# A temporal shift moved from GpSimd to a matmul, and a routing stage moved into the norm stage ahead of it

**Trace summary.** The page is one execution under the profiler, slowest core; times in us unless marked ns, Lnnn a source line. Parts: engine busy times, 40 slices in busy tenths (PEclk is TensorE's granted clock), DMA queues, the critical chain, the costliest instruction groups (busy, mean ns, idle before and its releaser), DMA issues. The chain is left out here.

```text
span 2480.7 us, 38639 instructions
## 1 busy us (share of the span) xinstructions
PE 2083.1 (84%) x10920; PEld 1044.9 (42%) x10920; DVE 1455.7 (59%) x3131; ACT 1330.8 (54%) x2445; POOL 1017.9 (41%) x1050
## 2 busy tenths in 40 slices
PE   8878456673999990599999989999889999649996
PEld 3432233342333330255555533333277888513332
DVE  6762578986444440266666634444368788617888
ACT  6650343342555550377777745555456666437885
POOL 3330321221766667211111177777356666302222
PEclk9988787685999995699999999999899999869998
DMA  6654433334444541455555424454001111123332
GB/s 199 211 141 106 105 96 84 93 89 123 106 112 114 124 111 39 110 141 140 138 140 141 128 58 91 91 109 104 21 23 38 38 37 37 38 61 98 113 109 71
DMA packets 171119, 243.56 MB, mean 98 GB/s; under 512 B 55907, under 2 KB 141892, under 8 KB 167812
## 3 DMA queue, kind: packets, MB, share of 16 engines
q1 hardware_dynamic: 148100, 209.66, 32.8%
q0 software_dynamic: 22912, 32.61, 5.2%
HBM read 157.91 MB, written 77.82 MB: 95 GB/s over the span
## 5 line engine op out<-in xcount | busy, mean ns | idle before, releaser
L1241 ACT ACTIVATE hidden<-hidden_psum,b 128x896 f32<-128x896 f32 x384 | 365.9, 1003 | 302.9 <-PE hidden_psum L1113 301.5
L1113 PE MATMUL hidden_psum<-tokens,w 64*128 64x448 f32 x1536 | 344.5, 568 | 29.6 <-PEq L841 29.2
L1295 DVE SCALAR_TENSOR_TENSOR weighted<-y_psum,b,w_bc 128x448 f32<-128x448 f32 x192 | 131.2, 683 | 386.9 <-PE y_psum L1128 386.9
L169 PE MATMUL ln_xc<-X,centre 128*128 128x448 f32 (+1 forms) x448 | 238.4, 618 | 114.1 <-DVE X L695 95.1
L1128 PE MATMUL y_psum<-hidden,w 128*64 128x448 f32 x1536 | 331.8, 554 | 0.0
L1254 ACT ACTIVATE hidden<-hidden_psum,block_weights 128x256 f32<-128x256 f32 x560 | 219.7, 474 | 178.4 <-PE hidden_psum L1177 178.3
L1026 POOL DMA_INDIRECT scr_sorted<-moved_rows,position x256 | 252.8, 988 | 77.6 <-issue 73.1
L1044 POOL DMA_INDIRECT moved_rows<-scr_sorted_out,position x256 | 248.3, 970 | 79.9 <-issue 77.7
L209 ACT ACTIVATE ln_r<-ln_var,eps 128x448 f32<-128x448 f32 x224 | 142.1, 634 | 248.3 <-PE ln_var L194 125.9
L1113 PEld LDWEIGHTS hidden_psum<-tokens,w 64*128 64x128 f32 x1536 | 133.6, 188 | 212.9 <-issue 107.9
L1036 POOL DMA_DIRECT2D scr_sorted_out<-block_rows_out x140 | 75.5, 539 | 345.2 <-DVE block_rows_out L1327 339.0
(11 more groups left out here) (200 smaller groups left out, 3436.3 us busy)
## 6 DMA issues: line engine op xcount, KB each, us to landing
w_bc<-scr_wtok SPq DMA_DIRECT2D x48, 896.0 KB
block_weights<-in_pair_w SPq DMA_DIRECT2D x140, 258.5 KB, 2.8
scr_xn<-xn SPq DMA_DIRECT2D x80, 224.0 KB, 1.9
tokens_plus_y<-scr_xn SPq DMA_DIRECT2D x56, 224.0 KB, 2.7
out<-out_tile SPq DMA_DIRECT2D x56, 224.0 KB, 2.4
X<-in_x SPq DMA_DIRECT2D x6, 1792.0 KB, 9.0
scr_sorted<-zero SPq DMA_DIRECT2D x56, 165.0 KB, 3.5
block_rows<-scr_sorted SPq DMA_DIRECT2D x140, 66.0 KB, 2.5
```

The lines of the kernel that those rows point to most:

```text
L169: pe.matmul(self.xc[:, b, 0:TW], CEN[:], x, start=True, stop=True).then_inc(self.centred, 1)
L1113: mm = pe.matmul(hp[:, s % 2, a, 0:TW], w1[rows_of, s * P:(s + 1) * P], S[rows_of, b, :], start=True, stop=True)
L1241: act.activation(hs[:, k % (2 * CH0)], hp[:, k % 2, :, 0:TW], ACT.Gelu, bias=b1[:, e, c:c + 1])\
```

**Starting point.**

- median of 3 runs: 2487.89 us (2479.85 to 2490.38)
- profiled execution: 2482.88 us
- its span, first to last instruction: 2480.7 us
- mean granted clock of TensorE: 0.909
- PE, DVE, ACT, POOL busy: 84%, 59%, 54%, 41% of the span
- second norm's stage, placing block: 261 to 566 us, 566 to 607 us
- first dense half, wait for the scatter: 607 to 935 us, 935 to 1013 us

**Computes.**

```
gate_l = tanh(conv3d(x_l)); gate_r = tanh(conv3d(x_r))      # channels 0-15, 16-31
y_l = gate_l * x_l;         y_r = gate_r * x_r
y_l = roll(y_l, -1, frames) + (x_l - y_l)                   # shift by one frame
y_r = roll(y_r, +1, frames) + (x_r - y_r)
x = x + concat([y_l, y_r, x_keep])
t = tokens(x); xf = layernorm(t over channels)              # 50176 tokens of 64
top_w, top_i = top_k(xf @ Wg + bg, 2); top_w = softmax(top_w)
out = sum over experts e: w_dense[:, e] * (gelu(xf @ W1[e] + b1[e]) @ W2[e] + b2[e])
t = t + out                                                 # 8 experts, hidden 256
```

**Change tried.** The subtraction and the choice of partitions become one product on PE with a constant 128 x 128 matrix of 1, -1 and 0. The 32 own rows of both frames and the 64 neighbours' rows lie in one tile `shifted_and_own`, loaded with five DMAs a group and asked three tiles ahead; the product goes to one accumulator buffer `shift_psum`, from which DVE adds. For that buffer's place the norm has three `ln_xc` buffers instead of four. The placing steps move into the last turns of the norm's loop: row counts and pair weights in turn 46, the count on PE in turn 47 (between centring of tile 47 and the shift of tile 48, into `shift_psum`, so PE then waits until DVE has used the sums), the base steps and the first chunk of positions in turn 47, the others in turns 48 to 50, and the blocks' pairs in turn 51. POOL, which has no subtraction any more, sends the first two groups of rows within that stage. A fetch is issued after half of a group's scatters, with two semaphores for even and odd groups. The loads and top-2 choices of the placing block stand at the start of the experts' block, where PE begins with the first `ups` and then transposes the first token weights.

```diff
@@ second norm's stage
+        EARLY = 2
+        def fetch(pool, j):
+            wait(pool, sent[j % 2], 16 * 16 * (j // 2))
+            pool.dma_start(move[:, j % 2], ROWS_OF[2 * j:2 * j + 2].rearrange("t p w -> p t w"))\
+                .then_inc(rows_in[j % 2], 16)
+        def send(pool, j, ahead):
...
+            for g in range(16):
+                if g == 8 and j + 1 < NJ:
+                    ahead(j + 1)
+                sub, im = divmod(g, 2)
+                pool.indirect_dma_start(XS, ...).then_inc(sent[j % 2], 16)
...
+            dps = psum(ctx, "shift_psum", [P, 512])
-            ln = Norm(ctx, "ln2", 4, 2)
+            ln = Norm(ctx, "ln2", 3, 2)
+            RANKED = CHUNK * (NCH + 1) + 5
...
+                    load(0, 0)
                     for n in range(NT + 6):
-                        if n % 4 == 0 and n < NT:
-                            wait(sp, added, n - 4)
-                            load(n, n // 4 % 2)
+                        g = n + 3
+                        if g % 4 == 0 and g < NT:
+                            wait(sp, shifted, g - 4)
+                            load(g, g // 4 % 2)
...
-                    for n in range(NT):
-                        if n % 4 == 0:
-                            pool.wait_ge(z_in[n // 4 % 2], 96 * (n // 8 + 1))
-                        d = zs[:, n // 4 % 2, n % 4]
-                        pool.tensor_tensor(d, d, zo[:, n // 4 % 2, n % 4], ALU.subtract).then_inc(moved, 1)
+                    fetch_stored(0)
+                    for j in range(EARLY):
+                        pool.wait_ge(place_done, BASED + 3 * (2 * j // CHUNK) + 3)
+                        send(pool, j, fetch_stored)
...
+                    def shift(n):
+                        if n % 4 == 0:
+                            pe.wait_ge(z_in[n // 4 % 2], 80 * (n // 8 + 1))
+                        pe.matmul(dps[:, 0:TW], sel[:], win[:, n // 4 % 2, n % 4], start=True, stop=True).then_inc(shifted, 1)
...
                             ln.pe_centre(pe, n, n, tile(X, n))
+                        if n == RANKED + 2:
+                            count_rows()
+                        if n + 1 < NT:
+                            shift(n + 1)
                         if 0 <= n - 4 < NT:
                             rows_of(n - 4)
...
-                            dve.wait_ge(moved, n + 1)
-                            dve.tensor_tensor(x, x, zs[:, n // 4 % 2, n % 4], ALU.add).then_inc(added, 1)
+                            dve.wait_ge(shifted, n + 1)
+                            dve.tensor_tensor(x, x, dps[:, 0:TW], ALU.add).then_inc(added, 1)
...
+                        for s in placed_at(n):
+                            place_step(s)
@@ the placing block is removed; experts' block
-                    fetch(0)
-                    for j in range(ST // 2):
-                        if j + 1 < ST // 2:
-                            fetch(j + 1)
-                        send(j)
+                    for j in range(EARLY, NJ):
+                        send(pool, j, fetch_next)
...
+                    sp.dma_start(w1[:], A["w1"]).then_inc(consts, 16)
...
+                    store_weights(sp, 0)
+                    for b in range(2):
+                        sp.wait_ge(wt_stored[b], 16 * SUB)
+                        load_weights(sp, b, b)
...
+                    pe.wait_ge(consts, 80)
                     ups(0, 0, 0)
+                    transpose_weights(pe, 0)
```

More of the change, by code:

```diff
@@ L503, in build @@
             seen = sbuf(ctx, "rank_seen", [GW, NPR, CG])
-            rps = psum(ctx, "rows_psum", [P, 2, 512])
-            ln = Norm(ctx, "ln2", 4, 2)
-            consts, zeroed, moved, added, rows_ready, raw_done, lg_done, rank_done = (
-                sem(ctx, "p3_" + s) for s in ("consts", "zeroed", "moved", "added", "rows_ready", "raw", "lg_done", "rank"))
+            lane = sbuf(ctx, "lane", [GW, 2])
+            before = sbuf(ctx, "before", [GW, GW])
+            ones = sbuf(ctx, "ones_gw", [GW, GW])
+            row = sbuf(ctx, "row_counts", [GW, NCH, NPR])
+            nb = sbuf(ctx, "pair_blocks", [GW, 3, NPR])
+            end_b = sbuf(ctx, "pair_end", [GW, NPR])
+            beg_b = sbuf(ctx, "pair_begin", [GW, NPR])
+            base = sbuf(ctx, "pair_base", [GW, NCH, NPR])
+            found = sbuf(ctx, "base_found", [GW, CG])
+            signed = sbuf(ctx, "half_tanh", [GW, NCH * CG])
+            thp = sbuf(ctx, "pair_tanh", [GW, NCH * CG])
+            past = sbuf(ctx, "pairs_past", [GW, NPR])
+            pidf = sbuf(ctx, "pair_of_block", [GW, 2])
+            pidi = sbuf(ctx, "pair_of_block_i", [GW, 2], I32)
+            rps = psum(ctx, "rows_psum", [P, 2, 512])
+            dps = psum(ctx, "shift_psum", [P, 512])
+            ln = Norm(ctx, "ln2", 3, 2)
+            consts, prepared, shifted, added, rows_ready, raw_done, lg_done, rank_done = (
+                sem(ctx, "p3_" + s) for s in ("consts", "prepared", "shifted", "added", "rows_ready", "raw", "lg_done", "rank"))
+            place_done, counted, thp_done, pid_out = (sem(ctx, "p3_" + s) for s in ("place", "counted", "tanh", "pid"))
             z_in = [sem(ctx, f"p3_z{b}") for b in range(2)]
@@ new lines, in count_rows @@
+                    def count_rows():
+                        pe.wait_ge(place_done, COUNT_STEPS)
+                        for c in range(NCH):
+                            mm = pe.matmul(before_of[:, c], before[:], row[:, c], start=True, stop=(c == 0))
+                            for d in range(c):
+                                mm = pe.matmul(before_of[:, c], ones[:], row[:, d], start=False, stop=(d == c - 1))
+                        for c in range(NCH):
+                            mm = pe.matmul(total_of, ones[:], row[:, c], start=(c == 0), stop=(c == NCH - 1))
+                        mm.then_inc(counted, 1)
+                        pe.wait_ge(place_done, BASED)
@@ L821, in build @@
         with ExitStack() as ctx:
-            lane = sbuf(ctx, "lane", [GW, 2])
-            before = sbuf(ctx, "before", [GW, GW])
-            ones = sbuf(ctx, "ones_gw", [GW, GW])
-            row = sbuf(ctx, "row_counts", [GW, NCH, NPR])
-            nb = sbuf(ctx, "pair_blocks", [GW, 3, NPR])
-            end_b = sbuf(ctx, "pair_end", [GW, NPR])
-            beg_b = sbuf(ctx, "pair_begin", [GW, NPR])
-            base = sbuf(ctx, "pair_base", [GW, NCH, NPR])
-            look = sbuf(ctx, "base_lookup", [GW, 2, NPR, CG])
@@ L936, in build @@
-        with ExitStack() as ctx:
             pr = sbuf(ctx, "weighted", [P, 2, TW])
@@ L1088, in _ @@
                     sp.wait_ge(pid_in, 16)
-                    sp.wait_ge(sent, 16 * ST * SUB * 2)
+                    for b in range(2):
+                        sp.wait_ge(sent[b], 16 * 16 * NJ // 2)
                     for n in range(3):
@@ L1997 @@
     a["rows_gate"] = rows_gate
+    shift_sel = zeros(2, 2, 2 * HALF, 2, C)
+    for im in range(2):
+        shift_sel[0, im, :, im, :2 * HALF] = np.eye(2 * HALF)
+        shift_sel[1, im, :, im, :2 * HALF] = -np.eye(2 * HALF)
+    a["shift_sel"] = shift_sel.reshape(P, P)
     pairs = [(x, y) for x in range(E) for y in range(x + 1, E)]
```

268 lines of the change are left out of this document (131 added, 137 removed).

**Estimate beforehand.** The norm's stage is bound by a loop of waits, the stretch behind by the scatter's end. Blocks starting at 953 instead of 1013.4 (-60.5 us) and -3.5 behind give -64 from 2482.9: 2420 us, range 2395 to 2462.

**After the run.** Faster: a run takes 3.2% less time than it did.

The changed kernel takes 2404.8 us (median of 4 runs, 2403.72 to 2407.74) against 2485.66 of the kernel before on the same chip: a ratio of 0.9678 (95% interval 0.9654 to 0.9702). The forecast was 2420, with a range of 2395 to 2462, and the measured time lies inside it. The profiled execution took 2403.72 us, its span is 2401.8.

The account below looks back on a forecast made before the run.

Parts of the forecast that it names:

- The loop: Second norm's tile loop: a warm tile takes 2.5 us of DVE plus 1.9 for two PE products, 4.4 against 3.71 before.
- The chunk: Ranking in the norm's loop: eight tiles take 43 us warm, 57 all low; 47 taken, against 48.1 before.
- The placing: Counting and position lookups inside the norm's stage: 87 us from 520, so the experts' block starts at 607 us.
- the likeliest case: The forecast proper: norm's stage ends between 592 and 625 us, time 2405 to 2438, chance 0.57.
- The experts' start: Start of the experts' block: first weighted add comes 28 us after it, against 7.4 today, costing 20.6 us.
- The scatter: POOL's row scatter: 14 remaining groups of 22.8 us end at 930, ahead of the dense half at 953.
- border wait: POOL's wait between scatter groups for the group just issued to land: 3.2 us of each 26.0 us group, expected to go.
- Contention between the lookups and the scatters: DVE lookups beside POOL's early scatters: 0 taken, at most 9 us on DVE kept for the range.
- The first blocks: PE's 7.1 us wait at the fourth sorted block: half goes, -3.5 us, bounds 0 and 7.
- the loop staying warm: Rival: no clock fall behind long turns, 43 us per chunk, end 587 to 592, time 2400 to 2405; chance 0.12.
- The scatter ending last: Rival: scatter groups stay at 25 to 28 us, blocks start 22 us later, time 2442; chance 0.10.
- the cases with low clock throughout: Rival: PE low through the whole norm's stage, 6.5 to 7 us per tile, end 685, time 2498; chance of slower 0.06.

Follow-up runs that it names:

- both edits on it: Changed kernel with no group sent early and each fetch at the border between groups, waiting for the group just sent: 2490.9 us, ratio 1.0027 to the kernel before.

**Why the prediction was right, and where it was off.**

- **The loop.** Forecast a turn of 4.4 us from 2.5 plus two products; 4.40 measured, and the rows of PE show the wait for the scaling that the sum was built on. Swapping the two products removed it. No load of shifted rows is waited for behind the first. That the stalls' end is paid back by the longer turn held for the most part: asking early alone took 24.8 us from the stretch up to tile 46, the change 7.2, and turn 46 began at 513.0 after the change and 518.5 before it.
- **The chunk, the step that was mis-sized.** Forecast 47 us, measured 44.7. The arithmetic without low clock was 43; I had added 4 for turns at the low clock. Such turns of 6.05 us did come, directly behind the long ones, but only three in the four chunks (turns 30, 38 and 39): 1.2 us a chunk. The fourteen turns ahead took 2 us more than forecast. So turn 46, forecast at 520, came at 513.0, which is 7 of the 15 us by which the time was missed.
- **The placing.** Forecast 87 us from turn 46 to the experts' block, measured 82.8. The lookups of turns 48 to 50 made turns of 8.03 us each, as 2.5 + 5.5 says, and the pause around the count took 5.9 instead of 7.5: PE counted in 2.9 us instead of 5.4, at the full clock instead of the low one at which I had read it. Here too the low clock was over-counted. The other way, from the last add to the end it took 19.0 us for the 16 that were carried over: the store of the blocks' pairs, which the move put at the end of this stage, is not in the sum. The stage's end came at 595.8 for 607, inside the span of 592 to 625 that I had given the likeliest case.
- **The experts' start.** Forecast 28 us to the first weighted output, measured 28.3. From there to the last 316.6 us, forecast 316.8.
- **The scatter.** Forecast 22.8 us a group and an end 23 us ahead of the dense half with 3 us for a landing, measured 21.8 (596.52 to 880.10 is 13 groups) and 40 us without a landing. POOL no longer waits at a fetch for a landing. The 3.2 us of border wait taken off were too few: the twelve waits between the first and the thirteenth group sum to 47.2 us, 3.9 each, as one of 8.4 is put down to issue in the profile, and with 3.9 the sum gives 22.1. The 24.6 us from which the scatter decides leave out the landing of 3; with it they are 24.4. Contention between the lookups and the scatters was taken as nothing. On DVE that held: the lookup's product and reduction took 2.02 and 3.19 us beside the scatters, for 2.02 and 3.17 without. On POOL it did not: three early scatters took 2.0 to 2.5 us for 0.93, some 4 us together, and the slack of 16 us that POOL had ahead of the border covered them.
- **The first blocks.** Forecast -3.5, measured -5.4, and -1.5 in the rest of the program, which I had at nothing. Of the 5.4 us, 2.8 are PE's wait at the fourth block; a quieter time did not come. What ends that wait is gathered rows, not weights, in both kernels (landed at 1032.61 and 955.21), and after the change they were asked at 947.0, still behind two broadcasts issued from 941.8 on.

The rivals: the loop staying warm came nearest (its end of 587 to 592 against 595.8, its time of 2400 to 2405 against 2404.8). That its time fits is luck: low turns were there, the end came 4 us behind its range, and the blocks made up for it. The scatter ending last was not so by 40 us, but it took both edits on it to be sure of that. Nothing of the cases with low clock throughout showed.

**What to carry to other kernels.**

When a loop runs over several engines, look at which product stands behind which wait on its engine: a product that needs nothing from this turn belongs ahead of the one that does, and 43 us of the stage lay in that order here. A stall at the head of every group of loads is first a question of when they are asked. And when one transfer stream ends last, shorten it by its waits first, and then look at what ends last next: here a slack of 40 us says that no further work on the scatter would pay.

**What the runs showed of the hardware.**

Arithmetic on POOL slowed DVE: beside POOL's subtraction an add took 1.53 us for 0.61 and the ranking's product 2.96 for 2.02. Up to tile 46 of the kernel before, the 14 adds that overlap a subtraction took 1.53 us in the median and the other 33 took 0.62, while the refinement L220, which reads one of its inputs from the accumulator, took 0.61 to 0.63 either way. With the indirect scatters it was POOL that waited: the lookups kept their 2.02 and 3.19 us, and in each of the three lookups beside them the one scatter that starts during the product took 2.12, 2.52 and 2.03 us for 0.93 and ended 0.8 us behind the product. Such scatters stand at 2.0 to 2.5 us in the trace of every run with early groups. Scatters beside the reduction took 0.93 to 0.96. The Trainium skill ("GPSIMD Engine Reference", Key points) names contention with VectorE instructions of two SBUF inputs; the subtraction and the scatters both agree with it, and the reduction, with one input, shows none.

The landing of sixteen indirect scatters that were just issued was waited for by 1.5 us where the DMA engines were nearly idle (a share of 0.08) and by up to 11.1 where other transfers filled them (0.97); a kernel with that wait in its chain spread over 35 us from execution to execution. A wait that ends with a landing is not a constant.
